# Cached keys turned by block copies and VectorE's 32x32 transpose instead of TensorE

### What is the reference?

```python
x = x + lora(x, A, B, adapter_ids)
q, k, v = x @ Wq.T, x @ Wk.T, x @ Wv.T        # 32, 8 and 8 heads of 128
q, k = rope(rmsnorm(q, q_norm_w)), rope(rmsnorm(k, k_norm_w))
k_all = concat([k_cache[block_table], k])     # 512 cached + 128 new keys
v_all = concat([v_cache[block_table], v])
scores = where(valid, q @ k_all.T / sqrt(128), -1e30)
o = softmax(scores) @ v_all
return x + o @ Wo.T
```

### Which lines change?

`turn_keys` is gone. SyncE copies the 512 gathered keys of a step within SBUF, in 16 DMAs: each takes 32 partitions and 32 columns of the four key tiles, and puts them where they stand after the 32x32 blocks have changed places. VectorE then transposes each 32x32 block in place of its grid (`nc.vector.transpose`, 128x512), from `key_blocks` to `key_turned`; these two reuse the memory of the LoRA weights, which are spent by then. ScalarE's rounding and VectorE's subtraction of the cached keys read `key_turned` in SBUF instead of PSUM. The copies of step `i + 3` are issued in body `i`, and the block transpose of step `i + 2` stands in VectorE's body `i` right behind `rotate_k`. SyncE's loads of the weights move into the same loop, and the semaphores that counted three turns a step count two.

```diff
@@ SyncE
-            for g in range(HK):
-                if g:
-                    wait_weights(sp, g - 1, PIECES)
-                    sp.dma_start(w_raw[:], w_qkv[g]).then_inc(w_loaded, 16)
-                wait_weights(sp, g, IN_PIECES)
-                sp.dma_start(w_raw[:, 0:REP * HID], w_o[g]).then_inc(w_loaded, 16)
+            def move_blocks(s):
+
+                sp.wait_ge(gathered[s.slot], gather_count(s))
+                if s.at == 0:
+                    sp.wait_ge(down_done, 2)
+                else:
+                    sp.wait_ge(blocks_turned, s.count(1, 0))
+                for j in range(P // 32):
+                    for a in range(P // 32):
+                        sp.dma_start(key_blocks[32 * j:32 * j + 32, :].rearrange("p (q a c) -> p q a c", q=KT, a=P // 32)[:, :, a, :],
+                                     kv_raw[32 * a:32 * a + 32, s.slot, 0:KT, 32 * j:32 * j + 32]).then_inc(blocks_moved, 16)
+
+            move_blocks(Step(0))
+
+            def body(i):
+                fetched = i + 3
+                if i.at == -1:
+                    wait_weights(sp, 0, IN_PIECES)
+                    sp.dma_start(w_raw[:, 0:REP * HID], w_o[0]).then_inc(w_loaded, 16)
+                if fetched.real:
+                    move_blocks(fetched)
+                if i.real and i.batch == 1 and i.group + 1 < HK:
+                    wait_weights(sp, i.group, PIECES)
+                    sp.dma_start(w_raw[:], w_qkv[i.group + 1]).then_inc(w_loaded, 16)
+                if i.real and i.batch == NB - 2 and i.group + 1 < HK:
+                    wait_weights(sp, i.group + 1, IN_PIECES)
+                    sp.dma_start(w_raw[:, 0:REP * HID], w_o[i.group + 1]).then_inc(w_loaded, 16)
@@ TensorE
-            def turn_keys(s):
-
+            def turn_new_key(s):
                 pe.wait_ge(masked, (s - 1).count(REP, 3))
-                pe.wait_ge(gathered[s.slot], gather_count(s))
-                for k in range(KT):
-                    last = nc.tensor.transpose(score_ps[:, 0, 0, k * P:(k + 1) * P], kv_raw[:, s.slot, k, 0:P], ident)
-                last.then_inc(kq_turned, 1)
@@ scores
-                    pe.wait_ge(kq_lo, s.count(3, 3))
+                    pe.wait_ge(kq_lo, s.count(2, 2))
+                    pe.wait_ge(keys_lo, s.count(1, 1))
@@ ScalarE
             def split_keys(s):
-                act.wait_ge(kq_turned, s.count(3, 1))
-                nc.scalar.activation(kt_hi[:, 0:L], score_ps[:, 0, 0, :], ACT.Copy).then_inc(kq_hi, 1)
+                act.wait_ge(blocks_turned, s.count(1, 1))
+                act.wait_ge(scores_done, (s - 1).count(REP, REP))
+                nc.scalar.activation(kt_hi[:, 0:L], key_turned[:], ACT.Copy).then_inc(keys_hi, 1)
@@ VectorE
             def lo_keys(s):
-                dve.wait_ge(kq_hi, s.count(3, 1))
-                nc.vector.tensor_tensor(kt_lo[:, 0:L], score_ps[:, 0, 0, :], kt_hi[:, 0:L].bitcast(F32),
-                                        ALU.subtract).then_inc(kq_lo, 1)
+                dve.wait_ge(keys_hi, s.count(1, 1))
+                nc.vector.tensor_tensor(kt_lo[:, 0:L], key_turned[:], kt_hi[:, 0:L].bitcast(F32),
+                                        ALU.subtract).then_inc(keys_lo, 1)
+
+            def turn_blocks(s):
+
+                dve.wait_ge(blocks_moved, s.count(256, 256))
+                if s.at:
+                    dve.wait_ge(keys_lo, s.count(1, 0))
+                nc.vector.transpose(key_turned[:], key_blocks).then_inc(blocks_turned, 1)
@@ VectorE, body, behind rotate_k(ahead)
+                if ahead.real:
+                    turn_blocks(ahead)
@@ GpSimd, gather
-                pool.wait_ge(kq_turned, (s - 2).count(3, 2))
+                pool.wait_ge(blocks_moved, (s - 2).count(256, 256))
```

More of the change, by code:

```diff
@@ L127, in program @@
         lora_bt = sb("lora_bt", [P, CH, P])
+        key_blocks = lora_bt[:].rearrange("p c n -> p (c n)")
         lora_at = sb("lora_at", [P, HID])
@@ L146, in program @@
         kv_raw = sb("kv_raw", [P, 2, KT + 1, KVW])
+        key_turned = lora_at
         kt_hi = sb("kt_hi", [P, NK], F32R)
@@ L222, in program @@
         masked, bias_ready, inv_ready = sem("masked"), sem("bias_ready"), sem("inv_ready")
+        blocks_moved, blocks_turned, keys_hi, keys_lo = (
+            sem("blocks_moved"), sem("blocks_turned"), sem("keys_hi"), sem("keys_lo"))
         v_hi_ready = sem("v_hi_ready")
@@ L278, in _ @@
             sp.dma_start(w_in[:, :, 0:QW], w_first[:, :, 0:QW]).then_inc(w_loaded, 16)
-            for g in range(HK):
-                if g:
-                    wait_weights(sp, g - 1, PIECES)
-                    sp.dma_start(w_raw[:], w_qkv[g]).then_inc(w_loaded, 16)
-                wait_weights(sp, g, IN_PIECES)
-                sp.dma_start(w_raw[:, 0:REP * HID], w_o[g]).then_inc(w_loaded, 16)
+            def move_blocks(s):
[22 more added lines that the diff above has]
+                    sp.dma_start(w_raw[:, 0:REP * HID], w_o[i.group + 1]).then_inc(w_loaded, 16)
+            bodies(body)
             for b in range(NB):
@@ L338, in q_projection @@
                 last.then_inc(q_proj_done, 1)
-            def turn_keys(s):
+            def turn_new_key(s):
                 pe.wait_ge(masked, (s - 1).count(REP, 3))
-                pe.wait_ge(gathered[s.slot], gather_count(s))
-                for k in range(KT):
-                    last = nc.tensor.transpose(score_ps[:, 0, 0, k * P:(k + 1) * P], kv_raw[:, s.slot, k, 0:P], ident)
-                last.then_inc(kq_turned, 1)
-            def turn_new_key(s):
                 pe.wait_ge(k_ready, s.count(1, 1))
@@ L355, in turn_queries @@
                 else:
-                    pe.wait_ge(kq_lo, (s - 1).count(3, 3))
+                    pe.wait_ge(kq_lo, (s - 1).count(2, 2))
                 pe.wait_ge(q_ready, s.count(1, 1))
@@ L376, in turn_probs @@
                 if k == 1 and (s + 1).real:
-                    pe.wait_ge(kq_lo, (s + 1).count(3, 3))
+                    pe.wait_ge(kq_lo, (s + 1).count(2, 2))
                 elif k < 2:
@@ L470, in body @@
                 if ahead.real:
-                    turn_keys(ahead)
                     turn_new_key(ahead)
@@ L508, in split_keys @@
             def split_keys(s):
-                act.wait_ge(kq_turned, s.count(3, 1))
-                nc.scalar.activation(kt_hi[:, 0:L], score_ps[:, 0, 0, :], ACT.Copy).then_inc(kq_hi, 1)
+                act.wait_ge(blocks_turned, s.count(1, 1))
+                act.wait_ge(scores_done, (s - 1).count(REP, REP))
+                nc.scalar.activation(kt_hi[:, 0:L], key_turned[:], ACT.Copy).then_inc(keys_hi, 1)
             def split_new_key(s):
-                act.wait_ge(kq_turned, s.count(3, 2))
+                act.wait_ge(kq_turned, s.count(2, 1))
                 nc.scalar.activation(kt_hi[:, L:NK], score_ps[:, 0, 1, 0:P], ACT.Copy).then_inc(kq_hi, 1)
             def split_queries(s):
-                act.wait_ge(kq_turned, s.count(3, 3))
+                act.wait_ge(kq_turned, s.count(2, 2))
                 nc.scalar.activation(qt_hi[:], turn_ps[:, 1, :], ACT.Copy).then_inc(kq_hi, 1)
@@ L654, in rotate_q @@
                 dve.wait_ge(q_proj_done, s.count(1, 1))
-                dve.wait_ge(kq_turned, (s - 1).count(3, 3))
+                dve.wait_ge(kq_turned, (s - 1).count(2, 2))
                 rotate(s, REP, proj_ps[:].rearrange("p (h d) -> p h d", h=REP), 0, q_cos, q_sin, q_rotated)
@@ L670, in lo_keys @@
             def lo_keys(s):
-                dve.wait_ge(kq_hi, s.count(3, 1))
-                nc.vector.tensor_tensor(kt_lo[:, 0:L], score_ps[:, 0, 0, :], kt_hi[:, 0:L].bitcast(F32),
-                                        ALU.subtract).then_inc(kq_lo, 1)
+                dve.wait_ge(keys_hi, s.count(1, 1))
[6 more added lines that the diff above has]
+                nc.vector.transpose(key_turned[:], key_blocks).then_inc(blocks_turned, 1)
             def lo_new_key(s):
-                dve.wait_ge(kq_hi, s.count(3, 2))
+                dve.wait_ge(kq_hi, s.count(2, 1))
                 nc.vector.tensor_tensor(kt_lo[:, L:NK], score_ps[:, 0, 1, 0:P], kt_hi[:, L:NK].bitcast(F32),
@@ L680, in lo_queries @@
             def lo_queries(s):
-                dve.wait_ge(kq_hi, s.count(3, 3))
+                dve.wait_ge(kq_hi, s.count(2, 2))
                 nc.vector.tensor_tensor(qt_lo[:], turn_ps[:, 1, :], qt_hi[:].bitcast(F32),
@@ L931, in scale_k @@
                 pool.wait_ge(k_scale_ready, s.count(1, 1))
-                pool.wait_ge(kq_turned, (s - 2).count(3, 2))
+                pool.wait_ge(kq_turned, (s - 2).count(2, 1))
                 nc.gpsimd.tensor_scalar(kv_raw[:, s.slot, KT, 0:P], k_sum[:], inv_rms[:, s.slot, REP:REP + 1], 1.0,
```

### What did one profiled run look like?

The page is one execution under the profiler, slowest core; times in us unless marked ns, Lnnn a source line. Parts: engine busy times, 40 slices in busy tenths (PEclk is TensorE's granted clock), DMA queues, the critical chain, the costliest instruction groups (busy, mean ns, idle before and its releaser), DMA issues.

```text
span 1165.1 us, 20371 instructions
## 1 busy us (share of the span) xinstructions
PE 1129.3 (97%) x6720; PEld 991.0 (85%) x6720; DVE 931.3 (80%) x2680; ACT 751.3 (64%) x2144; POOL 645.5 (55%) x765
## 2 busy tenths in 40 slices
PE   5789999999999999999999999999999999999997
PEld 2678888888888888888988888888888888888885
DVE  8787787877878788887878778787787878888774
ACT  3476676766766676665766667676676667666563
POOL 7565465555655556555655556555565555655541
PEclk9899999999999999999999999999999999999999
DMA  5120120211112012021021212021011201201100
GB/s 198 55 91 19 37 73 19 91 37 27 65 37 89 21 37 73 19 91 37 19 73 37 73 38 73 20 91 37 25 67 38 87 24 37 73 19 46 55 19 28
DMA packets 15625, 61.07 MB, mean 52 GB/s; under 512 B 1824, under 2 KB 2464, under 8 KB 13600
## 3 DMA queue, kind: packets, MB, share of 16 engines
q0 software_dynamic: 9216, 33.56, 9.2%
q1 hardware_dynamic: 6304, 26.21, 6.3%
HBM read 57.67 MB, written 2.10 MB: 51 GB/s over the span
## 4 chain that ended last, share of the span: by engine, by line
PE 90%; DVE 6%; ACT 1%; issue 1%; ACTq 0%
PE score_ps L369 17%; PE proj_ps L297 13%; PE proj_ps L299 13%; PE proj_ps L298 13%; PE turn_ps L383 10%; PE o_ps L297 7%; PE o_ps L298 6%; PE o_ps L299 6%; PE score_ps L345 2%; PE turn_ps L359 2%; DVE pt_lo L688 1%; DVE wo_lo L254 1%; DVE wqkv_lo L254 1%; PE score_ps L350 1%; PE turn_ps L426 0%
## 5 line engine op out<-in xcount | busy, mean ns | idle before, releaser
L943 POOL TENSOR_SCALAR probs<-probs,row_inv 128x640 f32<-128x640 f32 x256 | 207.7, 814 | 258.8 <-DVE row_inv L710 258.7
L528 ACT ACTIVATE probs<-probs,row_bias,inv_rms 128x640 f32<-128x640 f32 x256 | 235.3, 919 | 86.4 <-DVE row_bias L705 85.7
L523 ACT ACTIVATE pt_hi<-turn_ps 128x512 fp32r<-128x512 f32 x320 | 188.7, 591 | 154.7 <-PE turn_ps L383 154.7
L688 DVE TENSOR_TENSOR pt_lo<-turn_ps,pt_hi 128x512 fp32r<-128x512 f32 x320 | 218.1, 686 | 59.8 <-ACT pt_hi L523 54.7
L698 DVE CUSTOM_DVE_ANT_0 probs<-score_ps,mask 128x640 f32<-128x640 f32 x256 | 208.8, 816 | 8.0 <-PE score_ps L369 1.3
L297 PE MATMUL proj_ps<-wqkv_hi,xt_hi 128*128 128x256 f32 (+1 forms) x512 | 179.4, 350 | 7.1 <-DVE xt_lo L802 7.1
L383 PE MATMUL turn_ps<-const,probs 128*128 128x128 f32 x1280 | 181.5, 272 | 1.5 <-POOL probs L943 1.2
L299 PE MATMUL proj_ps<-wqkv_hi,xt_lo 128*128 128x256 f32 (+1 forms) x512 | 173.7, 339 | 0.0
L298 PE MATMUL proj_ps<-wqkv_lo,xt_hi 128*128 128x256 f32 (+1 forms) x512 | 172.3, 336 | 0.0
L383 PEld LDWEIGHTS turn_ps<-const,probs 128*128 128x128 f32 x1280 | 152.9, 140 | 20.6 <-POOL probs L943 1.4
L297 PE MATMUL o_ps<-pt_hi,v_hi 128*128 128x512 f32 x320 | 132.9, 415 | 7.8 <-DVE pt_lo L688 7.8
(11 more groups left out here) (108 smaller groups left out, 2379.7 us busy)
## 6 DMA issues: line engine op xcount, KB each, us to landing
w_raw<-w_qkv SPq DMA_DIRECT2D x7, 1536.0 KB, 6.5
w_raw<-w_o SPq DMA_DIRECT2D x8, 1024.0 KB, 4.9
out<-acc SPq DMA_DIRECT2D x8, 256.0 KB, 2.0
probs<-x_t SPq DMA_DIRECT2D x2, 512.0 KB, 5.1
probs<-x_t SPq DMA_DIRECT2D x1, 1024.0 KB, 10.8
w_raw<-w_qkv SPq DMA_DIRECT2D x1, 1024.0 KB, 13.9
kv_raw<-kv,rows_now POOLq DMA_INDIRECT x64, 4.4
w_raw<-w_qkv SPq DMA_DIRECT2D x1, 512.0 KB, 7.2
```

Of the source, the lines that this page charges most:

```text
L523: nc.scalar.activation(pt_hi[:, (s.at + k) % 2, :], turn_ps[:, k % 2, :], ACT.Copy).then_inc(p_hi, 1)
L528: nc.scalar.activation(row, row, ACT.Exp, bias=row_bias[:, s.slot, h:h + 1], scale=inv_rms[:, s.slot, h:h + 1], accum_out=row_sum[:, s.slo ...
L688: nc.vector.tensor_tensor(pt_lo[:, slot, :], turn_ps[:, k % 2, :], pt_hi[:, slot, :].bitcast(F32), ALU.subtract).then_inc(p_lo, 1)
L943: nc.gpsimd.tensor_scalar(row, row, row_inv[:, s.slot, h:h + 1], 1.0, ALU.mult, ALU.mult).then_inc(p_scaled, 1)
```

### How fast was the old version?

| | before |
|---|---|
| time, median of three | 1166.95 us |
| profiled execution, its time | 1166.86 us |
| profiled execution, its span | 1165.1 us |
| PE (matmul) busy | 1129.3 us (97%) |
| PEld (weight load) busy | 991.0 us (85%) |
| DVE (VectorE) busy | 931.3 us (80%) |
| ACT (ScalarE) busy | 751.3 us (64%) |
| POOL (GpSimd) busy | 645.5 us (55%) |
| DMA packets | 15625, of which 1824 under 512 bytes |
| chain of waits that ended last | PE 90%, DVE 6%, ACT 1% |

### What did the forecast say?

The prediction took TensorE, 97% busy over 64 steps of 17.18 us, to bound the kernel. It summed 1166.95 - 35.8 + 8 = 1139 us, rounded to 1138 us, with a range of 1128 to 1185 us.

### What happened to the run time?

Slower: a run takes 3.7% more time than it did.

The kernel takes 1208.99 us (median of four runs, 1205.94 to 1215.77) against 1167.21 us before: a ratio of 1.0367, interval 1.0321 to 1.0413. It became 41.8 us slower, where 29 us less were forecast.

A forecast was written before the change was run, and what follows sets the result against it.

The forecast's parts named there:

- 35.8 us taken off TensorE: TensorE's in-order stream: removing the four transposes of cached keys saves 0.56 us a step, 35.8 us in all.
- 8 us paid for VectorE's block transpose: VectorE, ahead of the lower half of the probabilities: 0.69 us operation priced at a quarter, 0.1 to 0.2 us a step.
- 16 copies at 0.42 us each, so that the blocks are there 2 us before VectorE needs them: SyncE's copies: 6.7 us to issue, 2.2 us to land, blocks there at about 613.3, wanted by 615.3.
- its strongest rival: SyncE's copies at 0.7 us: blocks 2.5 us late, VectorE stands, each step grows, 1290 us in all; slower overall 0.27.
- Making the lower key half from SBUF changes nothing on the path: Lower half of the cached keys, made from SBUF: claimed to change nothing on the path, so no time in the sum.
- a slack of 0.12 us a copy: SyncE's copies: the 2 us between blocks landing and being wanted, expressed for each of the 16 copies.

The follow-up runs named there:

- the run in which the copies were in time: The changed kernel with the last 5 of the 16 copies of each step left out; 1162.61 us, ratio 0.9960 to the kernel before.

### Why was the prediction wrong?

The forecast was 1138 us (its terms add up to 1139), from 35.8 us taken off TensorE and 8 us paid for VectorE's block transpose, with the copies 2 us early; the measured time was 1209 us.

**The step that failed: 16 copies at 0.42 us each, so that the blocks are there 2 us before VectorE needs them.** The 0.42 us was the duration of one issue, of a load of 128 short rows at the kernel's start; the next load started 0.47 us behind it. The copies within SBUF went out every 0.64 us: 16 took 10.24 us, and in one step looked at the transpose could start 12.3 us after the first, where 6.7 + 2.2 = 8.9 us were forecast. The 3.4 us more used up the 2 us of slack, and VectorE, which runs in order, stood for 49.8 us in all, in 35 of 64 steps, ahead of work that TensorE needed. TensorE's wait for that work rose from 7.8 to 57.2 us, of which 26.0 us remained in the run in which the copies were in time. The late copies are the main cause of the slowdown. It was shown from two sides: with five of the sixteen copies left out, which brings the blocks 3.2 us earlier, the kernel took 1162.6 us, 46 us less; with all copies kept and the transpose moved to a later place in VectorE's program it took 1168.7 us, 40 us less. Traffic is not the cause, as one copy a step in place of eleven gained nothing (1166.9 us), and the run with the transpose placed later kept all of it. The forecast named late copies as its strongest rival, 1190 us at 0.6 us a copy and 1290 us at 0.7, but let its range end at 1185 us, below both. The measured time lies between the two; the rival made every step longer, and VectorE waited in 35.

**"Making the lower key half from SBUF changes nothing on the path": failed in seven of 64 steps,** those in which low parts of the next key/value head's weights are made. Elsewhere the subtraction takes what it took before (0.68 against 0.69 us). But with both inputs in SBUF it takes 1.67 us when GpSimd subtracts a weight piece from SBUF beside it, and the weight piece that VectorE makes behind it, now beside GpSimd's low part of the values (605.54 to 607.10), takes 2.05 us, where it took 0.68 us before. In the kernel before, the same key subtraction stood beside the same GpSimd piece in the same seven steps with one input in PSUM, and took 0.69 us. In the changed kernel TensorE waited 2.8 us in each of them, and behind four of the seven it ran at half clock for a while. With five of the sixteen copies left out, cutting GpSimd's piece to 32 of 512 columns took the time from 1162.6 to 1142.4 us: these crowded steps cost 20 us, and would have eaten most of the gain even with the copies in time.

The Trainium skill, page "SBUF — State Buffer", section "SBUF: two separate sides", states that of a VectorE operation with two SBUF inputs and a GpSimd operation that reads SBUF, whichever starts first holds the shared port for the whole instruction and the other waits. The trace agrees: GpSimd's piece ran from 603.03 to 604.32, the slowed subtraction started at 603.21, and it ended at 604.88, 0.56 us behind the piece.

**The 35.8 us taken off TensorE: right in kind, too large.** The 0.56 us a step was the span of the weight loads. By the starts of the matmuls in the kernel before, the four transposes held TensorE for 611.65 - 611.21 = 0.44 us, 28 us in all:

```profile
611.21 0.60 PE L345 MATMUL score_ps<-const,kv_raw 128*128 128x128 f32 x4
611.65 0.27 PE L350 MATMUL score_ps<-const,kv_raw 128*128 128x128 f32 x1
```

Undisturbed steps confirm it: with five copies left out they take 16.72 us, against 17.17 us before.

**The 8 us for the block transpose: right in size by luck, wrong in place.** The operation took the 0.7 us that was estimated, and with five copies left out, cutting it to 32 of 512 columns gained 8 us (1162.6 to 1154.7 us). But it was priced at a little in every step, and in ordinary steps it cost nothing: they stayed at 16.72 us. Most of the 8 us lay in the seven crowded steps and the ones behind them.

**Left out of the sum: TensorE's clock.** Behind some of the long waits the granted clock was 0.50, and over the execution some 12 us more clock was lost than before. In the run at 1142.4 us, with the waits gone, the granted clock was 0.993 as before.

With nothing late and the crowded steps relieved, the change is worth 1167.1 - 1142.4 = 25 us: 64 steps of 0.45 us would be 29 us, but the first matmul on the values comes 2.9 us later (69.3 against 66.4 us). That this is near the 29 us that were forecast is luck, as a saving that was 8 us too large stood against a price of 8 us that ordinary steps do not pay. The crowded steps take back 20 us and the late copies 46 us. The 1142.4 us are of a kernel that leaves out keys and columns of weights; among the runs that leave out nothing, the one with the transpose placed later was the fastest, at 1168.7 us, no faster than before. A complete kernel with both remedies was not tried.

### What carries over to other kernels?

Price a chain of small DMAs by the distance of one issue to the next in a row of the same kind (partitions, memory on both sides), not by the duration of one load of another shape, and multiply before calling it hidden: a slack of 0.12 us a copy is none. Where an in-order engine waits for a transfer, put that wait as late in its program as the consumer allows. Before moving an input of VectorE from PSUM to SBUF, look for steps in which GpSimd works from SBUF beside it; an operation of that kind in the trace of the kernel before shows the price (here a weight piece of VectorE, 1.67 us beside GpSimd and 0.68 us otherwise).

### What did the runs show of the hardware that was not expected?

- SyncE's copies of 16 KB within SBUF, 32 partitions each, went out every 0.644 us with four runs of 128 bytes a partition and every 0.633 us with one run of 512 bytes. A load of 128 short rows from device memory at the kernel's start took 0.42 us to issue, and the next one started 0.47 us behind it. A full queue is not what makes the difference: with one copy a step the copy still took 0.585 us to issue (median). The partition count and the source in SBUF were not tried apart.
- VectorE's transpose of 32x32 blocks, 128x512 in 4-byte elements, takes 0.70 to 0.71 us, much as its other operations of that size.
- A VectorE subtraction of 128x512 took 0.69 us beside a GpSimd subtraction from SBUF when one of its inputs was in PSUM, and 1.67 us when both were in SBUF, seven times in each kernel.
- Some 131,000 packets of 128 bytes (149,280 under 512 bytes against 1,824) did no measurable harm to other work: with the transpose placed later they were all there, and an undisturbed step took 16.72 us, as with eleven copies a step and with one.
